# New instruction orders for a fused decoder layer: transfers queued by pair, and six filler matmuls between the first two groups of score maxima

## The diff under test

The lists of all five engines are new; the steps and their bodies stay the same, but for a third group of filler matmuls (`warm.2`, six products of zeros, 128x512, into a free bank), which stands between the last maxima of pair 0 and those of pair 1. SyncE's list is queued by pair: `store3` comes ahead of `store2` for pairs 1 to 3, `rows_m.0` ahead of `load_rows.2`, `rows_m.1` ahead of `load_rows.3`, and the gate is loaded after `load_rows.3`. TensorE does all of `max.1` and then starts with `prob.0`. `warm` with its count is the only step whose work changes:

```diff
--- before.py
+++ after.py
@@ -41,7 +41,7 @@
 M_ROWS = 3 * HP * NB
 UNITS = 5
 ATT_BANK = 6
-WARM = 9, 9
+WARM = 9, 9, 6
 
 RING = 2
 EPS_LN, EPS_DEN, EPS_Q = 1e-5, 1e-6, 1e-5
@@ -53,56 +53,55 @@
 ORDER = {
     "SP": """
         load_x.0 load_consts.0 load_decay.0 load_lin_qk.0 load_x.1 load_lin.0 load_wlin.0 load_x.2
-        load_cross.0 load_band.0 load_mix.0 load_had.0 load_x.3 load_ffn.0 load_ones.0 load_gate.0 load_gate.1
-        load_gate.2 load_gate.3 store1.0 store2.0 store3.0 load_rows.0 store1.1 store2.1 store3.1 store1.2
-        store2.2 load_rows.1 store3.2 store1.3 store2.3 load_rows.2 rows_m.0 store3.3 load_rows.3 rows_m.1
-        rows_m.2 rows_m.3 store_y.0 store_y.1 store_y.2 store_y.3""",
+        load_cross.0 load_band.0 load_mix.0 load_had.0 load_x.3 load_ffn.0 load_ones.0 store1.0 store2.0
+        store3.0 load_rows.0 store1.1 store3.1 store2.1 store1.2 store3.2 load_rows.1 store2.2 store1.3
+        store3.3 rows_m.0 load_rows.2 store2.3 rows_m.1 load_rows.3 load_gate.0 load_gate.1 load_gate.2
+        load_gate.3 rows_m.2 rows_m.3 store_y.0 store_y.1 store_y.2 store_y.3""",
     "PE": """
-        warm.0@7 xn1_t.0@6 warm.1@5 lin_qk.0@4 lin_v.0@3 xn1_t.1@2 lin_v.1@1 lin_qk.1@0 xn1_t.2@7 mix_bias.0@6
-        den.0@5 lin_qk.2@2 xn1_t.3@4 den_t.0@3 lin_v.2@6 lin_out.0@7 lin_v.3@0 lin_qk.3@5 w_mean.0@1 den.1@3
-        qk.0@4 den.2@2 v.0@6 den_t.1@7 less1.0 den_t.2@1 lin_out.1@5 less2.0 up_w.0@3 den.3@0 lin_out.2@2
-        den_t.3@6 qk.1@7 v.1@5 lin_out.3@1 less1.1 qk.2@4 less2.1 down_w.0@0 v.2@2 less1.2 qk.3@3 v.3@6
-        max.0.0@0 less2.2 less1.3 max.0.1@4 less2.3 max.0.2@0 max.0.3@2 max.0.4@4 m_t.0@7 max.1.0@0 max.1.1@2
-        max.1.2@4 max.1.3@0 max.1.4@2 max.2.0@4 prob.0.0@0 max.2.1@2 prob.0.1@0 max.2.2@4 pv.0.0 m_t.1@7
-        max.2.3@0 prob.0.2@2 pv.0.1 max.2.4@4 prob.0.3@2 pv.0.2 prob.0.4@0 max.3.0@2 pv.0.3 max.3.1@4
-        prob.1.0@0 max.3.2@2 pv.0.4 m_t.2@7 max.3.3@0 prob.1.1@4 pv.1.0 prob.1.2@2 att2.0@7 max.3.4@4
-        prob.1.3@0 pv.1.1 prob.1.4@2 pv.1.2 prob.2.0@4 pv.1.3 m_t.3@7 prob.2.1@0 pv.1.4 prob.2.2@2 att2_t.0@5
-        att2.1@4 pv.2.0 prob.2.3@0 mix.0@7 prob.2.4@4 pv.2.1 att2_t.1@7 pv.2.2 prob.3.0@2 pv.2.3 prob.3.1@0
-        pv.2.4 prob.3.2@4 mix.1@7 prob.3.3@2 pv.3.0 prob.3.4@0 att2.2@7 pv.3.1 ct.0@5 pv.3.2 ct.1@4 pv.3.3
-        att2_t.2@7 pv.3.4 mix.2@5 xn3_t.0@3 att2.3@2 xn3_t.1@4 had1.0@1 ct.2@0 had1.1@7 att2_t.3@6 mix.3@5
-        q1_t.0@3 up.0@4 ct.3@2 q1_t.1@6 xn3_t.2@0 up.1@1 had1.2@5 xn3_t.3@3 had2.0@7 had1.3@4 q1_t.2@2 up.2@6
-        had2.1@0 q2_t.0@1 q1_t.3@3 down.0@5 up.3@2 q2_t.1@7 had2.2@6 down.1@4 had2.3@1 q2_t.2@3 down.2@0
-        q2_t.3@5 down.3@2""",
+        warm.0@7 xn1_t.0@6 warm.1@5 lin_qk.0@4 lin_v.0@3 xn1_t.1@2 lin_qk.1@1 lin_v.1@0 xn1_t.2@7 den.0@6
+        lin_qk.2@5 den_t.0@2 lin_v.2@4 xn1_t.3@3 lin_out.0@1 den.1@7 lin_qk.3@6 lin_v.3@0 qk.0@2 v.0@3
+        den_t.1@1 less1.0 den.2@7 w_mean.0@5 less2.0 lin_out.1@4 den.3@6 den_t.2@0 den_t.3@3 qk.1@1
+        lin_out.2@2 v.1@5 down_w.0@4 less1.1 up_w.0@7 less2.1 qk.2@6 v.2@0 lin_out.3@2 less1.2 max.0.0@0
+        max.0.1@2 less2.2 max.0.2@0 max.0.3@2 qk.3@5 mix_bias.0@7 v.3@6 max.0.4@0 less1.3 warm.2@7 less2.3
+        m_t.0@6 max.1.0@2 max.1.1@0 max.1.2@2 max.1.3@0 max.1.4@2 prob.0.0@4 prob.0.1@0 prob.0.2@2 pv.0.0
+        prob.0.3@4 m_t.1@7 pv.0.1 prob.0.4@0 pv.0.2 max.2.0@2 pv.0.3 max.2.1@4 pv.0.4 max.2.2@0 max.2.3@2
+        prob.1.0@4 att2.0@7 max.2.4@0 pv.1.0 prob.1.1@4 prob.1.2@2 att2_t.0@7 prob.1.3@4 pv.1.1 prob.1.4@0
+        m_t.2@7 max.3.0@2 pv.1.2 max.3.1@4 mix.0@7 max.3.2@2 pv.1.3 max.3.3@0 pv.1.4 max.3.4@4 ct.0@7
+        prob.2.0@2 prob.2.1@0 att2.1@5 pv.2.0 prob.2.2@2 pv.2.1 m_t.3@4 prob.2.3@0 pv.2.2 prob.2.4@2
+        att2_t.1@7 pv.2.3 xn3_t.0@4 pv.2.4 had1.0@5 mix.1@7 att2.2@4 prob.3.0@0 prob.3.1@2 ct.1@7 att2_t.2@4
+        prob.3.2@0 pv.3.0 mix.2@7 pv.3.1 prob.3.3@2 pv.3.2 prob.3.4@0 ct.2@4 pv.3.3 pv.3.4 q1_t.0@7 att2.3@3
+        xn3_t.1@2 up.0@4 xn3_t.2@1 had1.1@0 att2_t.3@5 had1.2@6 mix.3@7 q1_t.1@2 up.1@4 ct.3@3 q1_t.2@1
+        had2.0@5 up.2@0 xn3_t.3@7 had1.3@2 had2.1@6 q2_t.0@4 q1_t.3@3 down.0@1 up.3@0 had2.2@7 q2_t.1@5
+        down.1@2 q2_t.2@4 had2.3@3 down.2@1 q2_t.3@6 down.3@0""",
     "ACT": """
-        exp_decay.0 copy_xn1_t.0 exp_lin.0 copy_xn1_t.1 exp_lin.1 copy_xn1_t.2 exp_lin.2 copy_xn1_t.3
-        sum_weights.0 sum_weights.1 exp_lin.3 raise_weights.0 part1.0 spread_v.0 round_weights.0 part2.0
-        raise_weights.1 part3.0 round_weights.1 keep_up.0 part1.1 spread_v.1 part2.1 part1.2 part3.1
-        keep_down.0 part2.2 spread_v.2 part1.3 spread_v.3 part3.2 part2.3 part3.3 keep_m.0 exp.0.0 exp.0.1
-        keep_m.1 exp.0.2 exp.0.3 exp.0.4 exp.1.0 copy_att2.0 keep_m.2 exp.1.1 exp.1.2 exp.1.3 exp.1.4 exp.2.0
-        keep_m.3 copy_att2.1 exp.2.1 copy_att2_t.0 exp.2.2 relu_mix.0 exp.2.3 copy_att2_t.1 exp.2.4 exp.3.0
-        copy_att2.2 exp.3.1 relu_mix.1 exp.3.2 exp.3.3 exp.3.4 copy_att2_t.2 copy_att2.3 relu_mix.2
-        copy_xn3_t.0 copy_xn3_t.1 copy_att2_t.3 round1.0 relu_mix.3 lower_q1.0 round1.1 relu_up.0 square.0
-        lower_q1.1 copy_xn3_t.2 relu_up.1 square.1 copy_xn3_t.3 round1.2 lower_q1.2 round2.0 relu_up.2
-        square.2 round1.3 lower_q2.0 lower_q1.3 round2.1 relu_up.3 square.3 lower_q2.1 round2.2 lower_q2.2
-        round2.3 lower_q2.3""",
+        exp_decay.0 copy_xn1_t.0 exp_lin.0 copy_xn1_t.1 exp_lin.1 copy_xn1_t.2 sum_weights.0 copy_xn1_t.3
+        sum_weights.1 exp_lin.2 exp_lin.3 part1.0 spread_v.0 part2.0 part3.0 raise_weights.0 round_weights.0
+        raise_weights.1 round_weights.1 part1.1 spread_v.1 part2.1 keep_up.0 part3.1 part1.2 spread_v.2
+        part2.2 part3.2 part1.3 spread_v.3 part2.3 part3.3 keep_m.0 keep_down.0 exp.0.0 exp.0.1 exp.0.2
+        keep_m.1 exp.0.3 exp.0.4 copy_att2.0 exp.1.0 exp.1.1 copy_att2_t.0 exp.1.2 exp.1.3 keep_m.2 exp.1.4
+        relu_mix.0 copy_att2.1 exp.2.0 exp.2.1 exp.2.2 keep_m.3 exp.2.3 exp.2.4 copy_att2_t.1 copy_xn3_t.0
+        copy_att2.2 relu_mix.1 exp.3.0 exp.3.1 copy_att2_t.2 exp.3.2 relu_mix.2 exp.3.3 exp.3.4 round1.0
+        copy_att2.3 lower_q1.0 copy_xn3_t.1 relu_up.0 copy_xn3_t.2 square.0 copy_att2_t.3 round1.1 relu_mix.3
+        lower_q1.1 round1.2 relu_up.1 square.1 lower_q1.2 relu_up.2 copy_xn3_t.3 square.2 round2.0 round1.3
+        lower_q2.0 lower_q1.3 round2.1 relu_up.3 square.3 lower_q2.1 round2.2 lower_q2.2 round2.3 lower_q2.3""",
     "DVE": """
-        zero_warm.0 set_consts.0 stats1.0 set_decay.0 set_ident_b.0 norm1.0 stats1.1 norm1.1 stats1.2 phi.0
-        set_bias.0 times_v.0 norm1.2 scan.0 set_band.0 stats1.3 set_mix_bias.0 phi.1 invert.0 norm1.3
-        times_v.1 scan.1 divide.0 phi.2 times_v.2 scan.2 residual1.0 stats2.0 norm2.0 scale_weights.0 phi.3
-        invert.1 times_v.3 invert.2 divide.1 scan.3 clip_weights.0 residual1.1 divide.2 stats2.1 invert.3
-        residual1.2 norm2.1 stats2.2 clip_weights.1 divide.3 norm2.2 residual1.3 stats2.3 norm2.3 max.0.0
-        max.0.1 max.0.2 max.0.3 max.0.4 combine_max.0 parts_m.0 max.1.0 max.1.1 max.1.2 max.1.3 max.1.4
-        combine_max.1 max.2.0 parts_m.1 max.2.1 max.2.2 max.2.3 max.2.4 combine_max.2 max.3.0 parts_m.2
-        max.3.1 max.3.2 max.3.3 divide2.0 max.3.4 combine_max.3 parts_m.3 divide2.1 divide2.2 residual2.0
-        stats3.0 residual2.1 norm3.0 stats3.1 norm3.1 divide2.3 scales1.0 residual2.2 scales1.1 stats3.2
-        norm3.2 residual2.3 stats3.3 differences1.0 norm3.3 differences2.0 scales1.2 differences1.1 scales2.0
-        differences2.1 scales1.3 scales2.1 differences1.2 differences2.2 output.0 differences1.3 scales2.2
-        differences2.3 output.1 scales2.3 output.2 output.3""",
+        zero_warm.0 set_consts.0 stats1.0 set_ident_b.0 set_decay.0 norm1.0 stats1.1 norm1.1 stats1.2 phi.0
+        set_band.0 times_v.0 norm1.2 scan.0 set_bias.0 phi.1 stats1.3 invert.0 times_v.1 scan.1 norm1.3
+        divide.0 residual1.0 invert.1 stats2.0 phi.2 times_v.2 norm2.0 scan.2 phi.3 times_v.3 scan.3 divide.1
+        scale_weights.0 residual1.1 invert.2 stats2.1 invert.3 clip_weights.0 norm2.1 divide.2 clip_weights.1
+        residual1.2 stats2.2 norm2.2 divide.3 residual1.3 stats2.3 max.0.0 max.0.1 norm2.3 max.0.2 max.0.3
+        set_mix_bias.0 max.0.4 combine_max.0 parts_m.0 max.1.0 max.1.1 max.1.2 max.1.3 max.1.4 combine_max.1
+        parts_m.1 max.2.0 max.2.1 max.2.2 max.2.3 divide2.0 max.2.4 combine_max.2 parts_m.2 max.3.0 max.3.1
+        max.3.2 max.3.3 max.3.4 residual2.0 combine_max.3 stats3.0 parts_m.3 norm3.0 divide2.1 divide2.2
+        residual2.1 stats3.1 norm3.1 residual2.2 scales1.0 stats3.2 norm3.2 divide2.3 scales1.1 differences1.0
+        differences2.0 scales1.2 residual2.3 stats3.3 differences1.1 norm3.3 scales2.0 differences2.1
+        scales1.3 differences1.2 scales2.1 differences2.2 output.0 scales2.2 differences1.3 differences2.3
+        output.1 scales2.3 output.2 output.3""",
     "POOL": """
```

(6 more changed lines are left out.)

## The computation

```python
x = x + linear_attention(layernorm(x))        # 16 heads, decay scan over time, q*kv/(q.ksum), then w_out
x = x + cross(layernorm(x), ctx)              # 8 heads, 64 "time" rows of 256 positions
x = x + ffn(layernorm(x))                     # 8-bit activations, ternary weights

# cross: attention over the 256 feature positions, |i-j| <= 64, exact softmax
q, k, v = split(x.T @ w_in.T + b_in)
scores = where(band, q @ k.T / sqrt(d), -max)
o = softmax(scores) @ v @ w_out.T + b_out
out = relu(o.T) * ctx @ w_ct + b_ct

# ffn: y = W(up) on quantised H(x), relu squared, then W(down) on quantised H(.), H = Walsh-Hadamard
q = clip(round(xh * scale), -127, 127) / scale     # scale = 127 / max|xh| per token
```

## Baseline

| | before |
|---|---|
| median of 3 runs | 132.06 us (131.39 to 133.14) |
| the profiled execution | 131.68 us |
| its span on the slowest core, core 7 | 129.7 us |
| spans of the other cores | 123.3 to 128.3 us |
| TensorE (PE) busy | 101.1 us, 78% |
| VectorE (DVE) busy | 80.8 us, 62% |
| ScalarE (ACT) busy | 65.2 us, 50% |
| GpSimd (POOL) busy | 28.4 us, 22% |
| chain that ended last | PE 37%, DMA 19%, DVE 16%, POOL 8%, ACT 8%, issue 8% |

### Profiler output for the unedited kernel

How to read it: one execution, slowest core, us unless ns; L and a number is a source line. 1 busy time by engine, 2 the same in 40 slices (tenths; PEclk the granted TensorE clock), 3 DMA queues, 4 the chain that set the end, 5 groups by cost and what they waited for, 6 DMA issues and landing times.

```text
span 129.7 us, 3761 instructions; the slowest of 8 cores (123.3 to 129.7 us)
## 1 busy us (share of the span) xinstructions
PE 101.1 (78%) x1506; PEld 72.6 (56%) x1506; DVE 80.8 (62%) x256; ACT 65.2 (50%) x108; POOL 28.4 (22%) x45
## 2 busy tenths in 40 slices
PE   6798989998996710390799989999999957678631
PEld 2257779966674410360767757666665844556420
DVE  3426999699740793098665897430039699995631
ACT  3103118399769500000333665887956578498260
POOL 5694144506210000000000000002021428425200
PEclk9999999999999995555557999999999999999997
DMA  2797894015399959978670000000000000001111
GB/s 61 137 284 162 180 305 103 1 31 171 68 184 250 217 63 194 243 154 140 124 123 12 9 7 6 5 6 9 5 5 0 0 0 0 0 0 43 45 40 43
DMA packets 13295, 11.13 MB, mean 86 GB/s; under 512 B 2118, under 2 KB 11974, under 8 KB 13278
## 3 DMA queue, kind: packets, MB, share of 16 engines
q1 hardware_dynamic: 13278, 10.89, 37.8%
HBM read 7.02 MB, written 3.67 MB: 82 GB/s over the span
## 4 chain that ended last, share of the span: by engine, by line
PE 37%; DMA 19%; DVE 16%; POOL 8%; ACT 8%; issue 8%; SPq 1%; DVEq 0%; POOLq 0%; ACTq 0%
PE banks L551 33%; DMA qk_rows<-qk_parts 12%; DMA qk_mov<-qk_rows 5%; PE banks L555 4%; POOL v_aug L1383 3%; DMA decay_in<-in_decay 2%; ACT qk_parts L873 2%; POOL q_ks L1413 2%; POOL q_kv L1420 2%; DVE top L1332 2%; POOL rstd L1396 1%; ACT q_t L873 1%; DVE had_b L1326 1%; DVE sums L1169 1%; DVE xn L1128 1%
## 5 line engine op out<-in xcount | busy, mean ns | idle before, releaser
L1215 DVE TENSOR_REDUCE blk_max<-banks 128x16 f32<-128x1024 f32 x20 | 23.6, 1219 | 13.7 <-PE banks L551 13.7
L873 ACT ACTIVATE probs<-banks 128x1024 f32<-128x1024 f32 x20 | 20.5, 1023 | 23.2 <-PE banks L551 23.2
L551 PE MATMUL banks<-qk_mov 48*64 48x128 bf16 (+3 forms) x512 | 19.3, 265 | 10.0 <-DMA qk_mov<-qk_rows 8.1
L551 PEld LDWEIGHTS banks<-qk_mov 48*64 48x64 bf16 (+1 forms) x512 | 11.4, 121 | 17.2 <-issue 9.7
L551 PE MATMUL banks<-probs,v_aug 128*32 128x128 f32 (+1 forms) x256 | 17.0, 316 | 0.0
L1428 POOL TENSOR_TENSOR gated<-mixed,gate 128x256 f32<-128x256 f32 x4 | 2.9, 724 | 59.4 <-ACT mixed L873 59.4
L551 PE MATMUL banks<-band,ident_b 64*64 64x128 bf16 (+2 forms) x288 | 14.7, 269 | 0.0
L551 PE MATMUL banks<-xn_t,wqkv 128*128 128x128 f32 x96 | 12.4, 280 | 0.5 <-ACT xn_t L873 0.5
L551 PEld LDWEIGHTS banks<-xn_t,wqkv 128*128 128x128 f32 x96 | 11.3, 191 | 1.7 <-issue 0.9
L551 PEld LDWEIGHTS banks<-probs,v_aug 128*32 128x32 f32 x256 | 9.5, 112 | 3.4 <-issue 1.8
L1254 DVE RECIPROCAL den_r<-banks 128x32 f32<-128x32 f32 x4 | 1.4, 358 | 14.0 <-PE banks L555 14.0
(11 more groups left out here) (137 smaller groups left out, 185.4 us busy)
## 6 DMA issues: line engine op xcount, KB each, us to landing
qk_mov<-qk_rows SPq DMA_DIRECT2D x8, 384.0 KB, 6.7
qk_rows<-qk_parts SPq DMA_DIRECT2D x8, 192.0 KB, 5.6
qk_rows<-qk_parts SPq DMA_DIRECT2D x12, 128.0 KB, 4.8
x_in<-in_x SPq DMA_DIRECT2D x4, 128.0 KB, 5.4
wqkv<-in_w_qkv SPq DMA_DIRECT2D x1, 512.0 KB, 5.6
w_raw<-in_w_up SPq DMA_DIRECT2D x1, 512.0 KB, 6.3
w_raw<-in_w_down SPq DMA_DIRECT2D x1, 512.0 KB, 8.9
gate<-in_ctx SPq DMA_DIRECT2D x4, 128.0 KB, 7.7
```

Of the source, the lines that this page charges most:

```text
L551: return nc.tensor.matmul(out, lhsT=lhsT, rhs=rhs, start=start, stop=stop, skip_group_check=not check)
L873: return nc.scalar.activation(out, in_, func, **kw)
L1215: v.tensor_reduce(out, pair_of("max", p, j)[:].rearrange("p r (w t) -> p r w t", t=BLK), AX.X, ALU.max).then_inc(unit_max_done, 1)
```

## On the chip

New time over old: 1.0506, so slower.

| | before | changed |
|---|---|---|
| median of the runs | 131.74 us (131.39 to 133.14) | 139.03 us (137.81 to 142.36) |
| ratio | | 1.0506, 95% interval 1.0407 to 1.0604 |
| the profiled execution | 131.68 us | 142.36 us |
| its span, slowest core | 129.7 us (core 7) | 140.3 us (core 0) |
| PE, DVE, ACT, POOL busy | 101.1, 80.8, 65.2, 28.4 us | 118.8, 82.6, 66.4, 28.3 us |

The kernel became 5% slower. Executions like the profiled one, in which six of the eight cores ran TensorE for long stretches at a reduced clock of 0.81 (means 0.777 to 0.831), and those over 1.5% above the fastest of their kernel are left out of the ratios, so a ratio can differ from that of the two medians.

A forecast was written before the change was run, and what follows sets the result against it. TensorE was taken to set the time from about 62 to 100 us, the transfers before that. Gains of 2.5 + 1 + 1 = 4.5 us off 132.1 gave 127.6 us, 8 times in 10 within 123.5 to 131.5.

The forecast's parts named there:

- The knot at 58 to 62 us: prob.0 behind max.2.0, rows_m.0 behind load_rows.2; removal moves TensorE's later work up to 3.3 us forward, counted as 2.5.
- Moving the gates late costs nothing: Gate loads on SyncE, put after load_rows.3: no cost expected, as gating comes much later.
- No earlier start of pair 1's maxima: load_rows.1 now waits for part3 of pair 2, so max.1 was expected to start no earlier.
- what pair 0 gains ahead of the weights' rounding is eaten by the late exponential: part3.0 gains by preceding the weights' rounding; sum_weights going ahead of exp_lin.2 eats that gain.
- The ffn of the first pairs moved ahead gives 1 us: Second attention's end, better overlapped with the first pairs' ffn as had1.0 and q1_t.0 move ahead: 1 us gain.
- If the clock comes back sooner, 1 us: TensorE after the removed wait: with no gap in the work, the clock's sooner return gives perhaps 1 us more.
- The fillers cost nothing: Filler matmuls lie in a TensorE wait: no cost, and no gain, since waits of several us follow.
- The strongest way to the other side: load_rows.1 slips some 4 us behind store3.2, late exp_lin.2 costs later pairs 2 more: 135 us; slower 0.12.

The follow-up runs named there:

- the second profile: The changed kernel run once more with nothing altered, as common base of the follow-up runs: 136.34 us, core spans 128.9 to 134.4 us.

## Afterwards

### Why the prediction was wrong

The prediction was 127.6 us (123.5 to 131.5), faster, with 0.12 for slower by over 2%; the change measured 5.1% slower (ratio 1.0506; medians 139.03 against 131.74 us).

**The main cause** is the new list of transfers. With SyncE's old list put back alone the ratio to the kernel before fell from 1.0506 to 1.0216, some 3.8 us (3.4 us by the means of six executions and four). In the new list the last load of rows (load_rows.3) stands behind the rows of pair 1's maxima, so SyncE can't issue it before those maxima are done and kept: 67.6 us instead of 59.8 in the mean of the cores, with the 512 KB of the gates right behind it. On core 3 of the first profile the DMA share is then 0.93 in 70 to 75 us, while TensorE runs through small matmuls at full clock (162 in these 5 us). On some cores (three of eight in the second profile) it stops in the middle of a step at the 829th matmul for 1.6 to 3.0 us with no semaphore to wait for, and the kernel's time is that of its slowest core. The clock then falls: on core 3 it is 1.00 in 70 to 75 us and 0.50 from 80 to 85 us.

The second cause is the new orders of the engines up to the first maxima. They cost 2.1% (1.0216 with them, 1.0008 without, both with SyncE's old list and the new orders behind the first maxima). In the mean span of a core, where single cores that stop count less, the two weigh about the same: 2.2 us for the list (133.3 to 131.1), 2.7 us for these orders (131.1 to 128.4).

The stop is one for want of instructions. TensorE's own instructions come in transfers of 16 KB, twelve in a run, some 260 instructions to each. TensorE stopped at one or both of two places, near the 579th and the 829th matmul, 40 times in all in four profiles: two of the changed kernel, one of it with the old orders up to the first maxima, and one of it with the gates loaded early. All 40 times it went on 1.2 to 1.5 us after such a transfer had ended, the fourth at the first place and the sixth at the second; between the two places lie some 512 instructions (weight loads and waits counted), two transfers' worth. The sixth begins when 730 to 763 matmuls have begun on all 24 cores of the three kernels that have the new orders behind the first maxima and no stop (the old list put back; the loads of rows put ahead; the new orders behind the first maxima alone). On the 15 cores that stop at the 829th matmul it begins 1.5 to 4.6 us after the 750th matmul, and on all but one of them only when 822 to 829 have begun. For example, on the core with the gap of 2.71 us from 76.5 it begins at 76.5, when 829 matmuls have begun; in the kernel before, and with the old list, the sixth begins at the 748th and the 753rd, at 73.4 us both times. The view of transfers in that gap (core 3 of the changed kernel, 76.3 to 77.5 us; queue, packets, MB, share) shows it, and in the window of 69 to 76 us there is none:

```profile
q1 hardware_dynamic: 233, 0.20, 53.4%
q8 instruction: 1, 0.02, 5.8%
```

The Trainium skill says in "Runtime: NRT & Kernel Launch", section "Instruction fetch mechanics", that an engine's instructions are held in a FIFO refilled in 16 KiB blocks by a DMA queue of its own, and that crossing a block is mostly hidden. The trace agrees on the size (0.02 MB for one), and in the kernel before on its being hidden; in the changed kernel 1.2 and 2.7 us of it are not, and there the measurement decides. Why the block begins late is not shown. That it waits behind data on the DMA engines is inferred from its late start and from the two edits that move data traffic and end the stop: with the gates loaded early, or with the loads of rows ahead of the rows of the maxima, no core stops at the 829th matmul, and the ratio is 1.0235 and 1.0253. Whether it was asked for late or held up the trace does not tell.

Point by point:

- *The knot at 58 to 62 us is taken out, which brings all behind it forward by 2.5 us.* The wait of 3.34 us did go, but only 0.6 us of it was seen: the first exponential of pair 0 ended at 61.3 instead of 61.9 us. The maxima of pair 1 were done 2.0 us later than before, and right behind, near the 579th matmul, TensorE stopped for 0.9 to 2.9 us on seven of eight cores. With only the loads of rows put ahead of the rows of the maxima again, this stop went and a wait for the rows of the maxima, 3.77 us on the slowest core, came back: this part of the list is no gain either way.
- *Nothing was counted for the rows of pair 1's maxima standing ahead of the last load of rows (rows_m.1 ahead of load_rows.3).* This is the step that failed most. The same reordering that frees prob.0 at pair 0 holds the next load back by 7.8 us at pair 1. With the old orders of the four engines behind the first maxima put back under the new list, where the maxima of pairs 2 and 3 are wanted early, it showed bare: 6.70 us of wait for that load, 7.82 for the one before it, and a ratio of 1.0981.
- *Moving the gates late costs nothing, as gating comes much later.* Wrong together with the late load of rows. The gate is not waited for, but its 512 KB fall on the time at which TensorE needs instructions. Put early alone, they gave back 2.7% by the ratios, and 1.7 us in the mean span of a core (133.3 to 131.6 us). Left late, with the loads of rows ahead again, they went with no stop on any core.
- *No earlier start of pair 1's maxima; what pair 0 gains ahead of the weights' rounding is eaten by the late exponential.* The direction was right, the size was not. Pair 0's third part was 2.6 us earlier (29.8 against 32.4), but pair 1's 2.5 us later. TensorE was idle for longer in front of it (busy 7.18 of 10 us in 25 to 35 on core 3, 9.22 on the slowest core before), the granted clock fell to 0.50 for 3.4 to 6.8 us between 31 and 39, and the products for q and k of pair 1 took 2.08 us instead of 1.13. qk.3 stood behind the waits of max.0 for VectorE, so that pair 3's parts came at 53.4 instead of 44.9 us. These orders up to the first maxima are the 2.1% (2.7 us) told above. Under the new list of transfers putting the old ones back gave nothing that could be told apart in the slowest core, as there TensorE stopped at the 829th matmul on all eight cores, for up to 3.4 us.
- *The ffn of the first pairs moved ahead gives 1 us.* The end behind the last attention did shorten by 1.2 us, but the steps moved in lengthened the stretch in which TensorE sets the time, by 1.5 us of matmuls at full clock. The new orders behind the first maxima alone, in the kernel before, measured 1.0008 (0.9961 to 1.0055), and 1.0 us more in the mean span of a core (128.4 against 127.4 us): there is no gain.
- *If the clock comes back sooner, 1 us.* It fell in more, shorter pieces: in all 17.9 us at half clock ahead of 100 us in the mean of the cores, against 18.3. No gain.
- *The fillers cost nothing.* They weren't tried alone. The low clock was not avoided.
- *The strongest way to the other side* was that the second load of rows (load_rows.1) slips by 4 us and the late exponential holds the later pairs up. That load slipped by 1.7 us; this way belongs to the smaller part of the loss, and it gave 135 us where 139 was measured.

### What to carry to other kernels

In a list of transfers played in order, price each new place twice: what it releases, and what now waits behind it for a signal that comes late; here a load held back behind the rows of one pair's maxima was paid one pair later. A transfer that nobody waits for can still have a cost, by what else is on the DMA engines when it runs; here, as far as the runs tell, that was the instruction stream of the busiest engine, and only together with a second late transfer. Two edits that end the same stop do not add: each gave most of what both give.

### What was not expected of the hardware

TensorE stopped inside a step, without a semaphore, at the same matmul count on different cores (575 to 580, and 825 to 829), for 0.8 to 3.4 us, and went on 1.2 to 1.5 us after the end of a 16 KB transfer of its instructions. It did so at one or both places on nearly all cores wherever the late loads of rows met the new orders behind the first maxima, and on no core where the loads of rows went ahead of the rows of the maxima, or where TensorE stood waiting for those loads. A stop of 2.71 us was followed by 5 us at a granted clock of 0.50.
